# Products of a constant in the gaps of the last router stage, and the fourth stage's counts four attention units earlier

## The diff under test

Constant matmuls (`keep_warm`, 128x512 bf16, into a free PSUM half) are put on TensorE: four after the last unit, ahead of `to_tokens`; then six ahead of turn, two ahead of project, eleven ahead of turn_h and three ahead of counts. The fourth stage's counts move from unit 138 to 134. ScalarE applies relu to all four quarters of the first expert unit and VectorE to none, so that the waits on `h_v` count one less. `number`, which reads the token numbers of the next group of four experts, moves from the second to the third unit of a group.

```diff
--- before.py
+++ after.py
@@ -118,13 +118,14 @@
     STAGE_ROUND = [2, 4, 6, 7, 8]
     BATCH = 4
     STEPS = ["turn", "project", "modulate", "turn_h", "logits", "counts"]
+    GAPS = {"turn": 6, "project": 2, "modulate": 0, "turn_h": 11, "logits": 0, "counts": 3}
     AT = [(30, 0, "turn"), (32, 0, "project"), (34, 0, "rstd"), (36, 0, "centre"), (38, 0, "modulate"),
           (42, 0, "turn_h"), (46, 0, "logits"), (54, 0, "counts"),
           (78, 1, "turn"), (80, 1, "project"), (82, 1, "rstd"), (86, 1, "centre"), (88, 1, "modulate"),
           (90, 1, "turn_h"), (92, 1, "logits"), (96, 2, "turn"), (98, 2, "project"), (100, 1, "counts"),
           (102, 2, "rstd"), (106, 2, "centre"), (108, 2, "modulate"), (110, 2, "turn_h"), (112, 2, "logits"),
           (118, 3, "turn"), (120, 3, "project"), (122, 2, "counts"), (124, 3, "rstd"), (126, 3, "centre"),
-          (127, 3, "modulate"), (128, 3, "turn_h"), (130, 3, "logits"), (138, 3, "counts")]
+          (127, 3, "modulate"), (128, 3, "turn_h"), (130, 3, "logits"), (134, 3, "counts")]
     ORDER = [(stage, step) for _, stage, step in AT if step not in ("rstd", "centre")] + [(STAGES - 1, step) for step in STEPS]
     ON_PE = [step for step in ORDER if step[1] != "modulate"]
     SIDE = {1: ("rows", 0), 8: ("bias", 0), 10: ("parts", 0), 14: ("parts", 1), 20: ("parts", 2), 24: ("parts", 3),
@@ -747,9 +748,11 @@
                 act.wait_ge(h_mm, 2 * n + 1)
                 if n >= 2:
                     act.wait_ge(y_mm, n - 1)
-                for f in range(2):
-                    ins = nc.scalar.activation(hid[:, n % 2, f, :], psS[n % 2][:, 0, P * f:P * f + P], ACT.Relu,
-                                               bias=b1c[:, f, e:e + 1])
+                if n == 0:
+                    act.wait_ge(h_mm, 2)
+                for f in range(FC if n == 0 else 2):
+                    ins = nc.scalar.activation(hid[:, n % 2, f, :], psS[n % 2][:, f // 2, P * (f % 2):P * (f % 2) + P],
+                                               ACT.Relu, bias=b1c[:, f, e:e + 1])
                 ins.then_inc(h_a, 1)
 
 
@@ -1246,17 +1249,18 @@
                                             op0=ALU.mult, op1=ALU.add))
 
             for n, (half, e) in enumerate(UNITS):
-                if n % GROUP == 1 and n // GROUP + 1 < 2 * SPE:
+                if n % GROUP == 2 and n // GROUP + 1 < 2 * SPE:
                     number(n // GROUP + 1)
                 if 2 <= n + 1 < len(UNITS):
                     take(n + 1)
-                dve.wait_ge(h_mm, 2 * n + 2)
-                if n >= 2:
-                    dve.wait_ge(y_mm, n - 1)
-                for f in range(2, 4):
-                    ins = V.tensor_scalar(hid[:, n % 2, f, :], psS[n % 2][:, 1, P * (f - 2):P * (f - 1)],
-                                          b1c[:, f, e:e + 1], 0.0, ALU.add, ALU.max)
-                ins.then_inc(h_v, 1)
+                if n:
+                    dve.wait_ge(h_mm, 2 * n + 2)
+                    if n >= 2:
+                        dve.wait_ge(y_mm, n - 1)
+                    for f in range(2, 4):
+                        ins = V.tensor_scalar(hid[:, n % 2, f, :], psS[n % 2][:, 1, P * (f - 2):P * (f - 1)],
+                                              b1c[:, f, e:e + 1], 0.0, ALU.add, ALU.max)
+                    ins.then_inc(h_v, 1)
                 factor(n)
                 if n >= 1:
                     finish(n - 1)
@@ -1557,7 +1561,8 @@
                     pe.wait_ge(s_exp, TOTAL)
                 else:
                     pe.wait_ge(h_a, n - 1)
-                    pe.wait_ge(h_v, n - 1)
+                    if n > 2:
+                        pe.wait_ge(h_v, n - 2)
                 for f in range(FC):
                     ins = T_.matmul(psS[n % 2][:, f // 2, P * (f % 2):P * (f % 2) + P], w1s[:, e, P * f:P * f + P], xeT[:, n % 2, :],
                                     start=True, stop=True)
@@ -1585,11 +1590,14 @@
                 for m in (n, n + 1):
                     if m in TOKENS_AT:
                         to_tokens(TOKENS_AT[m], parts_before(m), steps_before(m))
+            pe.wait_ge(s_exp, TOTAL)
+            keep_warm(4, psS[1][:, 0, :])
             to_tokens(NR - 1, 4, len(ORDER) - len(STEPS))
 
             pe.wait_ge(c_f2, 1)
             wait_for_last = read_flag(pe, late, "late")
             for step in STEPS:
+                keep_warm(GAPS[step], psS[1][:, 0, :])
                 router(STAGES - 1, step, NR)
                 if step == "turn_h":
                     with pe.If(wait_for_last == 0):
@@ -1606,7 +1614,8 @@
             def outputs(n):
                 e = UNITS[n][1]
                 pe.wait_ge(h_a, n + 1)
-                pe.wait_ge(h_v, n + 1)
+                if n:
+                    pe.wait_ge(h_v, n)
                 if n < 2:
                     pe.wait_ge(t_v, len(ORDER))
                 else:
```

## What the kernel has to compute

```python
x = L0_attn_x                                   # (2, 1024, 128)
h = _layernorm(x, axis=-1) * (1 + ca) + sa
x = x + ga * _L0_attn_ref(h, Wk, Wq, Wv, Wo, bo, kln_w, kln_b, qln_w, qln_b)
h = _layernorm(x, axis=-1) * (1 + cb) + sb
x = x + gb * _L0_ffn_ref(h, router_w, w1, b1, w2, b2)
# _L0_ffn_ref, with T = 2048 tokens, E = 8, C = 256, F = 512:
logits = jnp.einsum('gtd,de->gte', xt, router_w)
probs = jax.nn.softmax(logits, axis=-1)
gate = jnp.max(probs, axis=-1); idx = jnp.argmax(probs, axis=-1)
emask = jax.nn.one_hot(idx, E, dtype=x.dtype)
pos = jnp.cumsum(emask, axis=1) * emask - 1.0    # place within the expert; C and above is dropped
h = relu(einsum('gecd,edf->gecf', expert_inputs, w1) + b1)
expert_outputs = einsum('gecf,efd->gecd', h, w2) + b2
out = einsum('gecd,gtec->gtd', expert_outputs, combine)
```

## Where the time went without the edit

| what | value |
| --- | --- |
| time, median of three runs | 236.11 us (234.62 to 236.47) |
| the profiled execution's own time | 234.84 us |
| its span | 233.1 us |
| busy share: TensorE, VectorE, ScalarE, GpSimd | 87%, 62%, 75%, 49% |
| mean granted TensorE clock | 0.951 |
| granted clock, 180 to 184 us, 184 to 188, 188 to 196, 196 to 198, 198 to 226 | 1.00, 0.79, 0.50, 0.86, 1.00 |
| TensorE busy, 180 to 184 us and 184 to 188 | 2.09 and 1.09 us |
| TensorE idle before: to_tokens, turn, project, turn_h of the last stage | 0.93, 1.46, 0.56, 2.98 us |
| turn_h of the last stage (two tiles); the turn 4.6 us ahead of it | 0.66; 0.41 us |
| the fourth stage's logits, at a granted clock of 1.00 | 0.61 us |
| one product 128x512 bf16 with the constant `warmth`, mean of 21 | 488 ns |
| the fourth stage's slots ready; its first scatter starts | 181.71; 182.49 us |
| the reads of the sorted rows are issued; the first VectorE operation on them | 186.15; 188.98 us |
| VectorE operations between project and turn_h | 186.17 to 188.96 us |
| last sums with the values end; last VectorE operation of all ends | 181.43; 225.89 us |

### One profiled run, no edit

The page is one execution under the profiler, slowest core; times in us unless marked ns, Lnnn a source line. Parts: engine busy times, 40 slices in busy tenths (PEclk is TensorE's granted clock), DMA queues, the critical chain, the costliest instruction groups (busy, mean ns, idle before and its releaser), DMA issues.

```text
span 233.1 us, 7319 instructions
## 1 busy us (share of the span) xinstructions
PE 202.1 (87%) x2823; PEld 132.3 (57%) x2825; DVE 144.1 (62%) x531; ACT 175.1 (75%) x247; POOL 114.5 (49%) x197
## 2 busy tenths in 40 slices
PE   7897794998989999996999899999989459999960
PEld 2485661455445344422565677577757248999960
DVE  3899997958683973200138756653741577899860
ACT  2657596998989999997999988999989233444420
POOL 7047196677024150565666522743261303777883
PEclk9999798899999999999999999999999956999995
DMA  5870288694246650012221322342230070534332
GB/s 159 203 126 3 68 222 190 203 225 152 93 117 182 181 163 0 4 40 59 70 70 51 122 62 69 104 130 70 72 96 3 23 207 12 122 33 38 32 30 21
DMA packets 28061, 22.30 MB, mean 96 GB/s; under 512 B 2782, under 2 KB 26351, under 8 KB 28020
## 3 DMA queue, kind: packets, MB, share of 16 engines
q1 hardware_dynamic: 25012, 19.22, 31.3%
q0 software_dynamic: 3008, 2.54, 7.0%
HBM read 8.13 MB, written 5.34 MB: 58 GB/s over the span
## 4 chain that ended last, share of the span: by engine, by line
PE 57%; DVE 20%; ACT 9%; issue 5%; DMA 4%; POOL 3%; POOLq 1%; SPq 0%; ACTq 0%; DVEq 0%
PE psV L1469 23%; PE psS L1437 11%; ACT pbuf L731 8%; PE psS L1562 7%; PE psM L1615 3%; PE psS L1615 3%; PE psM L1503 2%; DMA stack<-parts 2%; PE psM L1508 2%; PE psM L1513 2%; DVE bst L779 2%; PE psM L1483 2%; DVE var L866 2%; DMA xt<-in_L_attn_x 2%; POOL parts L561 1%
## 5 line engine op out<-in xcount | busy, mean ns | idle before, releaser
L731 ACT ACTIVATE pbuf<-psS 128x1024 f32<-128x1024 f32 x144 | 134.6, 1069 | 10.5 <-PE psS L1437 8.8
L582 POOL TENSOR_SCALAR_AFFINE_SELECT pbuf<-pbuf 128x256 f32<-128x256 f32 x128 | 53.7, 440 | 70.6 <-ACT pbuf L731 70.0
L1469 PE MATMUL psV<-pbuf,vz 128*18 128x128 f32 (+1 forms) x1760 | 77.4, 310 | 3.0 <-ACT pbuf L731 1.9
L1469 PEld LDWEIGHTS psV<-pbuf,vz 128*18 128x18 f32 x1760 | 45.2, 98 | 26.8 <-issue 16.4
L1437 PE MATMUL psS<-stack 64*128 64x256 bf16 (+3 forms) x480 | 47.9, 297 | 4.9 <-DMA stack<-parts 1.9
L1437 PEld LDWEIGHTS psS<-stack 64*128 64x128 bf16 x480 | 17.0, 94 | 30.8 <-ACT pbuf L731 16.7
L608 POOL DMA_INDIRECT out<-sq,back x16 | 25.0, 1560 | 6.5 <-issue 4.2
L751 ACT ACTIVATE qkn<-psS,b1c 128x128 f32<-128x128 f32 x32 | 10.0, 363 | 16.9 <-PE psS L1562 16.8
L1562 PE MATMUL psS<-xeT,stack 128*128 128x128 f32 x128 | 19.0, 296 | 0.1
L568 POOL DMA_INDIRECT dispatched<-h,slot x14 | 13.8, 987 | 9.4 <-DVE slot L1138 5.7
L1562 PEld LDWEIGHTS psS<-xeT,stack 128*128 128x128 f32 x128 | 17.3, 210 | 0.5 <-DVE xeT L1168 0.5
(11 more groups left out here) (207 smaller groups left out, 264.4 us busy)
## 6 DMA issues: line engine op xcount, KB each, us to landing
stack<-parts SPq DMA_DIRECT2D x44, 128.0 KB, 2.7
stack<-in_L_ffn_w SPq DMA_DIRECT2D x32, 128.0 KB
stack<-spare SPq DMA_DIRECT2D x8, 256.0 KB, 5.9
dispatched<-zeros SPq DMA_DIRECT2D x8, 132.0 KB, 2.2
dispatched_last<-zeros SPq DMA_DIRECT2D x8, 132.0 KB, 3.2
xe<-dispatched SPq DMA_DIRECT2D x4, 264.0 KB, 4.3
xt<-in_L_attn_x SPq DMA_DIRECT2D x2, 512.0 KB, 4.0
out<-xt SPq DMA_DIRECT2D x3, 256.0 KB, 2.5
```

Of the source, the lines that this page charges most:

```text
L582: ins = nc.gpsimd.affine_select(out=v, in_=v, compare_op=ALU.is_ge, fill=0.0, base=0, pattern=[[0, 2], [1, P]], channel_multiplier=-1)
L731: nc.scalar.activation(pbuf[n % NPB][:, :, :], psS[(n + 2) % NPS][:, :, :], ACT.Exp).then_inc(s_exp, 1)
L1469: ins = T_.matmul(psV[r0:r0 + 2 * VW, c[0] * P:(c[0] + len(c)) * P], vz[:, b * NT + j, p // 4, p % 2 * 2 + g, z:z + 2 * VW], src[:, at[0]: ...
```

## A guess before measuring

A serial chain through the last router stage, then sixteen pipelined units ended by GpSimd's additions, set the end; the pipeline starts 2.2 us earlier (0.9, 0.7, 0.6), GpSimd allows 2.2 to 2.5: 233.9 us, range 232.6 to 235.9.

## Measured

New time over old: 0.9895, so faster.

With the change the kernel takes 233.38 us, median of five runs (232.85 to 235.0), beside 236.11 us before (five runs, 234.62 to 238.24): a ratio of 0.9895 with a 95% interval of 0.9859 to 0.9931, which is 1.6 to 3.3 us less.

The account below looks back on a forecast made before the run.

Parts of the forecast that it names:

- three terms: Start of the expert pipeline: slots about 0.9 us earlier, first output product waiting 0.7 us less and running about 0.6 us faster.
- The clock stays full, and turn_h and the logits give 0.25 and 0.38 us: Last router stage: constant products fill most of each gap, TensorE's clock stays full; turn_h gives 0.25 us, logits 0.38.
- The slots come 0.9 us earlier: Last router stage: counts follow three constant products, not a slow hidden product, so slots come about 0.9 us before 194.89.
- The first output product waits 0.7 us less: First expert unit: the output product no longer waits for VectorE's relu behind the counts, 0.7 us more gained.
- The first output product runs 0.6 us faster: First expert unit: after its earlier start the first output product itself runs about 0.6 us faster.
- The pipeline starts 2.2 us earlier: Sixteen expert units after the last router stage: together they start 2.2 us earlier, though not all of that must arrive.
- The fourth stage's earlier counts shorten nothing: Fourth router stage: sorted rows come about 4 us earlier, shortening nothing alone, since VectorE reached them without a wait.
- GpSimd's additions end the kernel: Kernel's end: sixteen additions, about 1.85 us apart with two short waits, end it; the first can start some 1.4 us earlier.
- the later place of number removes most of their two waits, together 1.1 us: GpSimd's additions at the end: moving number later takes away most of two waits, together 1.1 us.
- a bound of 2.2 to 2.5 us on the gain: Kernel's end: GpSimd's earlier first addition and mostly removed waits allow a gain of 2.2 to 2.5 us.
- The way to the other side: Last router stage: clock falls all the same, constant products outlast their gaps, time 238.8 us; slower by over 1%: 0.09.
- its two terms: Last router stage at the fallen clock: constant products outlast their gaps by 1.7 us ahead of turn_h, 1.3 ahead of counts.

## Review

### Why the prediction was right, and which steps missed

The forecast was 233.9 us in a range of 232.6 to 235.9, and 233.38 us was measured. The main cause is TensorE's clock in the last router stage. Before the change it fell from 1.00 to 0.50 at about 186.3 us, 0.2 us after the products of project; with constant products in the gaps it stayed at 1.00. From the end of the last sums with the values to the end of the span the kernel took 51.67 us before, 49.61 with the change, and 51.41 with the change but without its constant products. So 1.80 of 2.06 us hang on them. Executions of which no timeline was read show it too: the granted clock, as a mean over a whole execution, was 0.937 to 0.958 in seventeen without the constant products, with or without the rest of the change, and 0.962 to 0.980 in twenty-five with all or most of them. The forecast was a gain of 2.2 us; that the sum came out at 2.1 is in part luck, as one of its three terms came out larger and two smaller, as told below.

```profile
185.45 0.68 PE L1508 MATMUL psM<-wog,attnT 128*128 128x128 f32 x4 [0.56 <-issue]
```

```profile
186.00:188.00 2.00, 0.13 (x2) 0.00 (x0) 1.71 (x8) 0.56 (x2) 0.00 (x0) 0.58 0.36 78
```

Both are from before the change: project's products end at 186.13, and a mean of 0.58 over 2 us is 0.3 us at 1.00 and the rest at 0.50.

Of the clock the Trainium skill, page "TensorE: Matmul & The Clock Gate", section "What's actually happening", says that the throttled state is the default, that activity releases it, and that the two levels are 1.2 and 2.4 GHz. The trace agrees: in the last router stage each stretch shows 0.50 or 1.00, or a value between them where it changes, and at full clock the eleven constant products ahead of turn_h take 2.54 us, each 0.379 long, so that one starts every (2.54 - 0.379) / 10 = 0.216 us. The Trainium skill, page "TensorE: Matmul & The Clock Gate", section "Wait — 56ns, not 53.3ns?", has 215.7 ns for products of 512 columns, which agrees.

**The clock stays full, and turn_h and the logits give 0.25 and 0.38 us.** Right: 0.66 to 0.41 us, and 0.99 to 0.58.

**The slots come 0.9 us earlier, behind three constant products instead of a slow hidden product.** Right, with 1.06 us (13.46 to 12.40 from the last sums). What the prediction passed over is that these three products cost something themselves: with only them taken out the clock still stayed at 1.00 and the tail was 49.26 us, another 0.35 less.

**The first output product waits 0.7 us less, as ScalarE does all of the first relu.** Right as long as the clock is full: from the slots to its start 0.15 us pass instead of 0.78, and with the relu split again the tail was 50.25 us, 0.64 more. The two parts are not a plain sum. The constant products alone gave 1.38 us; the rest of the change alone, at the half clock, gave 0.26 us. At the half clock the first relu on ScalarE only lets the output product start 0.62 us earlier into a slower stretch, where it takes 1.92 us instead of 1.56.

**The first output product runs 0.6 us faster.** Mis-sized: it took 1.56 us and takes 1.13, so 0.43. The full-clock duration that the prediction itself set beside it, 1.06 us, would have given 0.5.

**The pipeline starts 2.2 us earlier.** Right: the first output product ends 2.12 us earlier (15.80 to 13.68), which is 1.06 + 0.63 + 0.43, where 0.9 + 0.7 + 0.6 was forecast. All of it arrives: from that end to the end of the span it is 35.9 us, to 0.1, in each of the seven kernels that keep all sixteen additions, with the constant products or without them, and wherever the first relu, the counts and number stood.

**The fourth stage's earlier counts shorten nothing, since VectorE reached the rows without a wait.** Right for the kernel before, not quite for the faster stage: with the counts at unit 138 again VectorE waited 0.34 us for the rows, the last addition started 0.14 us later, and the tail was 49.69 us, 0.08 more. The reads of the sorted rows are issued 3.2 us earlier against the last sums (4.72 to 1.49 us), not 4; nothing waited for them before the change or with it.

**GpSimd's additions end the kernel, and the later place of number removes most of their two waits, together 1.1 us.** This step failed, in both halves. The waits are there as before, only at the sixth and the tenth addition instead of the fifth and the ninth: beyond the usual 0.30 us of idle time they were 0.65 and 0.49 us and are 0.49 and 0.49, so 0.16 us went. GpSimd's start came 1.71 us earlier, where 1.4 was forecast, and its first two additions took 0.16 us less. And GpSimd's pace is not what sets the end: with the addition of unit 10 left out, so that 128 rows lack the expert's part, the tail fell by only 0.20 us where a queue that paces the end would have given 1.4, as it could then have followed VectorE's last result at once. With the change, from the tenth addition to the fifteenth, GpSimd was never more than 0.43 us behind the earliest start that VectorE's results allowed. The last addition starts 2.2 us after VectorE's last result because the last two results come 0.93 us apart and no two additions came closer than 1.84 us in any of the eight kernels; this last pair is all that GpSimd's pace holds back, by 0.9 us. The forecast came out all the same: GpSimd was taken as a bound of 2.2 to 2.5 us on the gain, and the pipeline's own gain of 2.1 us was already below it. That the wrong bound did no harm is luck.

That a timed ratio carries less here than a tail is a point by itself: the heads of eight executions spread over 3.1 us. They overlap between the five with the fourth stage's counts at unit 134 (180.6 to 183.7) and the three with them at 138 (181.4 to 182.6), so that no effect of the change on the head can be read from them. The clock's falls differ between these heads, but what share of the spread they make was not worked out. The kernel with the relu split again timed 0.9898, that with the constant products alone 0.9972, though their tails differ by 0.04 us; both intervals (0.9844 to 0.9951 and 0.9899 to 1.0044) hold what their tails say.

The way to the other side, in which the clock falls all the same, did not come. Its price of 238.8 us does not follow from its two terms: 236.1 + 1.7 + 1.3 is 239.1.

What stays open: which of the 23 other constant products are needed was not tried. Number's place was not changed by itself either, but the 35.9 us behind the first output product are the same with it early (35.87 and 35.84) and late, so it is worth no more than 0.1 us.

### What to carry to other kernels

Look at the granted clock of a short serial stage between two busy ones: here half the clock cost 1.8 us in a stage of 14 us, and constant products in gaps that TensorE spends waiting got it back. Let them end before the awaited operand comes, and put none where real products hold the clock already. Judge a change at the end of a kernel by the time from a common mark to the end, and test a suspected pacing engine by leaving one of its operations out, since an engine that finishes last need not be the one that paces. Look for the point from which all variants take the same time to the end; here it is the end of the first output product, and what was gained ahead of it arrived whole.

### What the runs showed of the hardware

- The clock fell ahead of most of the long gap. Before the change it fell at about 186.3 us, after the engine had been busy for 1.78 of the 4.8 us from 181.4 to 186.2 with no idle gap over 1.46 us; the gap of 2.98 us, from 186.13, had lasted 0.2 us. With the change but without its constant products it fell at about 188.3 us, 0.5 us after project's products had ended at 187.79. With the change the engine was busy for 7.44 of the 8.4 us from 183.6 to 192, and the clock stayed at 1.00.
- Before the change the clock came back late: the engine was busy from 190.4 us with one idle gap of 0.32 us, and the stretch from 196 to 198 us shows 0.86, the next one 1.00.
- An indirect addition of 128 rows from GpSimd takes 1.54 to 1.58 us, but 1.56 to 1.70 in the first two and once 1.67 later on, and the next starts 0.30 us later at the earliest. From VectorE's result to the start of a waiting addition 0.84 to 0.85 us passed, in all eight kernels. The Trainium skill, page "DMA: Bandwidth & Descriptors", section "SWDGE vs HWDGE vs iDMA", ties accumulation within a DMA to GpSimd; no run here tried another engine.
